# Routed experts behind a graph attention layer: tokens in one wave or in two, with the second wave's routing and the first wave's joining between the expert tiles

### What is the reference?

```python
# x 6250x256; 200000 edges sorted by dst; 4 heads of 64; 6 experts, top 2
h = layernorm(x) @ W                         # graph attention over src -> dst, with self loops
alpha = segment_softmax(leaky_relu(alpha_s[src] + alpha_d[dst]), dst)
x = x + segment_sum(h[src] * alpha, dst) + bias
f = layernorm(x)
rh = relu(f @ router_w1 + router_b1)
p = softmax(rh @ router_w2 + router_b2)      # 6 experts
top_w, top_i = top_k(p, 2); g = softmax(top_w)
h1 = relu(f @ expert_w1[e] + expert_b1[e])
h2 = relu(h1 @ expert_w2[e] + expert_b2[e])
o  = h2 @ expert_w3[e] + expert_b3[e]
x = x + sum over the two chosen experts of g * o
```

### What was edited?

The blocks are split into two waves, 0 to 3 and 4 to 6, each with its own regions of `slot_rows`, its own `expert_rows` tensor, its own list of tiles (33 and 26, together 59, in place of 54). Blocks 0 to 3 are routed ahead of the tiles. The routing of blocks 4, 5 and 6 is cut into stages that stand between the tiles, one block every 5 tiles beginning at tile 1; a wave's token rows are gathered when its tiles are stored, and those of the first wave are added two token tiles at a time between tiles 45 and 58 and stored. Only the second wave's 21 token tiles are joined behind the last tile. Smaller parts of it: normalization moves from VectorE to ScalarE (ACT); the running counts use one scan in place of seven adds; the residual stays in `acc` (no copy by ScalarE); the tile loops are unrolled; the PSUM banks of the transpose and of the two hidden layers go from two each to one each (bank 0, 2, 4), which frees banks 1, 3 and 5 for the router; gathers have room for 4 token tiles in place of 2 blocks.

```diff
-REGION = NW * P + TT
-NT = (2 * NW * P + EXPERTS * (TT - 1)) // TT
+WAVES = ((0, 4), (4, 7))
+REGIONS = [(b1 - b0) * BN + TT for b0, b1 in WAVES]
+WAVE_TILES = [(2 * (b1 - b0) * BN + EXPERTS * (TT - 1)) // TT for b0, b1 in WAVES]
+TILES_AT = [sum(WAVE_TILES[:w]) for w in range(len(WAVES) + 1)]
+NT = TILES_AT[-1]
+LAST_STAGE, SPACING, PICKS = 12, 5, 4
+def first_tile_of(b):
+    w = WAVE_OF[b]
+    return TILES_AT[w - 1] + 1 + SPACING * (b - WAVES[w][0])
+def stages(k):
+    return [(b, k - first_tile_of(b)) for b in range(WAVES[0][1], NB) if 0 <= k - first_tile_of(b) <= LAST_STAGE]
+def joined_at(n):
+    w = WAVE_OF[n // BW]
+    if w + 1 == len(WAVES):
+        return NT
+    wait = 12 if w == 0 else 3
+    return min(NT, TILES_AT[w + 1] + wait + (n - WAVES[w][0] * BW) // 2)
...
 # SyncE
+            def open_wave(w):
...
+                sp.wait_ge(lists_set, w + 1)
+                for e in range(EXPERTS):
...
+                    sp.dma_start(slot_rows[bass.ds(row, TT), :].rearrange("(p s) d -> p (s d)", s=2), zeros).then_inc(filled, 16)
+                sp.wait_ge(filled, 16 * EXPERTS * (w + 1))
...
+            for k in range(-4, NT):
...
+                for b in range(NB):
+                    if stored_at(b) == k:
+                        store_block(b)
+                if k + 4 < NT:
+                    load_tile(k + 4)
+                if k >= 0:
+                    store_tile(k)
...
 # GpSimd
-            pool.wait_ge(expert_out, 16 * NT)
...
+            for b in range(NB):
+                scatter_rows(b)
+            for w, (b0, b1) in enumerate(WAVES):
+                pool.wait_ge(picks_set, w + 1)
+                pool.wait_ge(expert_out, 16 * TILES_AT[w + 1])
+                for n in range(b0 * BW, b1 * BW):
+                    pick_rows(n)
...
 # TensorE
+            for k in range(-2, NT + 1):
+                for b, s in stages(k):
+                    if s == 5:
+                        turn_pe(b, (0, 1))
+                    if s == 6:
+                        turn_pe(b, (2, 3))
+                    if s == 7:
+                        router_pe(b)
+                    if s == 8:
+                        logits_pe(b)
+                    if s == 10:
+                        rank_pe(b)
...
 # VectorE
+            for k in range(-2, NT + 1):
...
+                    take_weights(k + 2, w1_now, ew1, h1_ps, w1_set)
+                if 0 <= k + 1 < NT:
+                    take_weights(k + 1, w2_now, ew2, h2_ps, w2_set)
+                for b, s in stages(k):
+                    if s == 0:
+                        sum_dve(b)
+                    if s == 1:
+                        stats_dve(b)
+                    if s == 2:
+                        aggr_dve(b)
+                    if s == 3:
+                        rstd_dve(b)
+                    if s == 8:
+                        logits_dve(b)
+                    if s == 9:
+                        top_dve(b)
+                    if s == 10:
+                        place_dve(b)
+                    if s == 11 and b + 1 == WAVES[WAVE_OF[b]][1]:
+                        lists_dve(WAVE_OF[b])
+                    if s == 12 and b + 1 == WAVES[WAVE_OF[b]][1]:
+                        picks_dve(WAVE_OF[b])
+                for n in range(NW):
+                    if joined_at(n) == k and k < NT:
+                        join_dve(n)
...
+                    dve.tensor_tensor(og[j % 2].rearrange("p (s d) -> p s d", s=2), bank[6 + j % 2][:, :].rearrange("p (s d) -> p s d", s=2),
                                       eb3[:, bass.ds(e * DIM, DIM)].unsqueeze(1).to_broadcast([P, 2, DIM]), ALU.add).then_inc(og_set, 1)
+            for n in range(NW):
+                if joined_at(n) == NT:
+                    join_dve(n)
```

More of the change, by code:

```diff
@@ L49, with stored_at @@
 TT = 256
-REGION = NW * P + TT
-NT = (2 * NW * P + EXPERTS * (TT - 1)) // TT
-assert NT % 2 == 0 and NT >= 8
-SUM_LINKS, ROUTE_LINKS = 5, 35
+WAVES = ((0, 4), (4, 7))
+WAVE_OF = [w for w, (b0, b1) in enumerate(WAVES) for b in range(b0, b1)]
+REGIONS = [(b1 - b0) * BN + TT for b0, b1 in WAVES]
+SLOTS_AT = [EXPERTS * sum(REGIONS[:w]) for w in range(len(WAVES) + 1)]
+WAVE_TILES = [(2 * (b1 - b0) * BN + EXPERTS * (TT - 1)) // TT for b0, b1 in WAVES]
[13 more added lines that the diff above has]
+    return min(NT, TILES_AT[w + 1] + wait + (n - WAVES[w][0] * BW) // 2)
+def stored_at(b):
+    return min(NT, joined_at(b * BW + BW - 1) + 2)
 def order_edges(nc, block, ctx, src, dst, src_pad, dst_pad, arena, pads, pads_set, edges_copied, bank, load_first_x):
@@ L397, in gnn_moe_program @@
-        at = [10400]
+        yn = [arena[:, (3 + 2 * i) * BN:(5 + 2 * i) * BN] for i in (0, 1)]
+        at = [7 * BN]
         def late(cols):
             at[0] += cols
-            assert at[0] <= ARENA - 2 * BW * DIM
+            assert at[0] <= ARENA
             return arena[:, at[0] - cols:at[0]]
-        pos_all, picked_at, gate_all = late(NW * 2), late(NW * 2).bitcast(i32), late(NW * 2)
-        pos_now, gate_now = [late(2 * BW).bitcast(i32) for i in (0, 1)], [late(2 * BW) for i in (0, 1)]
@@ L407, in gnn_moe_program @@
-        row_count, region_base, both, pos_e, pos_f, hit = late((BW + 1) * EXPERTS), late(EXPERTS), late(42), late(42), late(2 * BW), late(42)
-        tile_no, tile_end, tile_n, tile_e, tile_first, tile_hit = late(NT), late(EXPERTS), late(EXPERTS), late(NT), late(NT), late(NT * EXPERTS)
-        tiles_i, expert_list, start_list, fill_list = (late(n).bitcast(i32) for n in (EXPERTS, NT, NT, EXPERTS))
+        later, ones3 = late(P), late(P)
+        picked = [late(2 * DIM) for _ in range(PICKS)]
@@ new lines, in gnn_moe_program @@
+        xg, xt, h1t, h2t, og = ([late(2 * TT) for _ in (0, 1)] for _ in range(5))
+        pos_all, gate_all = late(NW * 2), late(NW * 2)
+        pos_int, picked_at = late(NW * 2).bitcast(i32), late(NW * 2).bitcast(i32)
+        carry, running, not_first = (late(EXPERTS * (BW + 1)).rearrange("p (e t) -> p e t", e=EXPERTS) for _ in range(3))
+        both, pos_e, hit = late(42), late(42), late(84)
+        region_base = [late(EXPERTS) for _ in WAVES]
+        tile_end, tile_n, tiles_i = late(EXPERTS), late(EXPERTS), late(EXPERTS).bitcast(i32)
@@ L410, in gnn_moe_program @@
+        fill_list = [late(EXPERTS).bitcast(i32) for _ in WAVES]
+        tile_no, tile_e, tile_first = late(max(WAVE_TILES)), late(max(WAVE_TILES)), late(max(WAVE_TILES))
+        beyond, shift, total = late(max(WAVE_TILES) * (EXPERTS - 1)), late(NW * 2), late(NW * 2)
+        expert_list, start_list = late(NT).bitcast(i32), late(NT).bitcast(i32)
         xblk = [column_data[:, i * BW * DIM:(i + 1) * BW * DIM] for i in (0, 1)]
+        w1_now, w2_now = ([column_data[:, 2 * BW * DIM + (2 * n + i) * 512:2 * BW * DIM + (2 * n + i + 1) * 512] for i in (0, 1)] for n in range(2))
@@ L416, in gnn_moe_program @@
         rstd = [sb(f"rstd{i}", BW) for i in (0, 1)]
+        shift3 = [sb(f"shift3_{i}", BW) for i in (0, 1)]
         rsum28 = sb("rsum28", BW * HEADS)
@@ L482, in gnn_moe_program @@
         block = ctx.enter_context(nc.Block())
[L485 to L502, removed]
         @block.sync
@@ L583, in _ @@
             sp.wait_ge(cols_set, STEPS)
[L584 to L587, removed]
+            for b in range(WAVES[0][1] + 2):
+                if b >= 2:
+                    sp.wait_ge(sums_set, b - 1)
                 load_x(sp, b, xblk[b % 2], xblk_in[b % 2])
[L591 to L616, removed]
@@ new lines, in load_tile @@
+            def load_tile(j):
+                w = max(w for w in range(len(WAVES)) if TILES_AT[w] <= j)
+                if j == TILES_AT[w]:
+                    open_wave(w)
+                row = sp.value_load(start_list[0:1, j:j + 1], min_val=SLOTS_AT[w], max_val=SLOTS_AT[w + 1] - TT)
+                if j >= 2:
+                    sp.wait_ge(xt_ps, j - 1)
+                sp.nop(nofuse=True)
+                sp.dma_start(xg[j % 2], slot_rows[bass.ds(row, TT), :].rearrange("(p s) d -> p (s d)", s=2)).then_inc(xg_in[j % 2], 16)
@@ new lines, in store_tile, with store_block @@
+            def store_tile(j):
+                sp.wait_ge(og_set, j + 1)
+                if j >= 1:
+                    sp.wait_ge(expert_out, 16 * j)
+                w = max(w for w in range(len(WAVES)) if TILES_AT[w] <= j)
+                n = j - TILES_AT[w]
+                sp.dma_start(expert_rows[w][n * TT:(n + 1) * TT, :].rearrange("(p s) d -> p (s d)", s=2), og[j % 2]).then_inc(expert_out, 16)
+            def store_block(b):
+                sp.wait_ge(joined, (b + 1) * BW)
+                last = P if b < NB - 1 else LAST_ROWS
+                sp.dma_start(out[b * BN:b * BN + (BW - 1) * P, :].rearrange("(t p) d -> p t d", p=P), token_rows(b)[:, 0:BW - 1, :]).then_inc(stored, 16)
+                sp.dma_start(out[b * BN + (BW - 1) * P:b * BN + (BW - 1) * P + last, :], token_row(b * BW + BW - 1)[0:last, :]).then_inc(stored, 16)
@@ new lines, in _ @@
+            for k in range(-4, NT):
```

(203 more changed lines are left out.)

406 lines of the change are left out of this document (135 added, 271 removed).

### Where does the old version spend its time?

How to read it: one execution, slowest core, us unless ns; L and a number is a source line. 1 busy time by engine, 2 the same in 40 slices (tenths; PEclk the granted TensorE clock), 3 DMA queues, 4 the chain that set the end, 5 groups by cost and what they waited for, 6 DMA issues and landing times. The chain is left out here.

```text
span 2904.9 us, 65385 instructions
## 1 busy us (share of the span) xinstructions
PE 2125.1 (73%) x16788; PEld 1610.1 (55%) x16789; DVE 1714.0 (59%) x5391; ACT 959.9 (33%) x2976; POOL 1827.9 (63%) x1790
## 2 busy tenths in 40 slices
PE   5467777777778778888878888888886445999900
PEld 4345555555556556666656666666664334888700
DVE  5545556556666666666767677768787773222223
ACT  3322223333333333333333334334443332333300
POOL 0277777777777777777777777777773562000076
PEclk9767788878888888888999899989998567999955
DMA  4653333333333333333333333333333223222244
GB/s 154 167 171 104 102 103 104 103 103 104 103 104 102 103 103 103 103 103 102 102 103 101 103 103 101 101 103 103 102 103 90 94 92 107 88 89 87 83 134 131
DMA packets 160994, 309.67 MB, mean 107 GB/s; under 512 B 41504, under 2 KB 89342, under 8 KB 160896
## 3 DMA queue, kind: packets, MB, share of 16 engines
q0 software_dynamic: 84960, 235.58, 29.9%
q1 hardware_dynamic: 64256, 69.35, 7.5%
q10 hardware_dynamic: 11712, 4.01, 0.5%
HBM read 263.10 MB, written 47.31 MB: 107 GB/s over the span
## 5 line engine op out<-in xcount | busy, mean ns | idle before, releaser
L664 POOL DMA_INDIRECT arena<-node_rows,column_data x1568 | 1607.6, 1025 | 569.5 <-issue 477.1
L1003 PE MATMUL bank<-arena 128*128 128x260 f32 x3904 | 1093.1, 430 | 1.1 <-DVE arena L1369 1.1
L1003 PEld LDWEIGHTS bank<-arena 128*128 128x128 f32 x3904 | 812.1, 217 | 211.0 <-DVE arena L1369 83.9
L1369 DVE SCALAR_TENSOR_TENSOR arena<-wexp,arena 128x512 f32<-128x512 f32 x976 | 668.3, 687 | 0.4 <-issue 0.4
L1336 DVE TENSOR_TENSOR_SCAN scan_ring<-flag_ring,bank 32x128 f32<-32x128 f32 x244 | 99.4, 408 | 570.8 <-PE bank L1051 566.0
L1324 DVE TENSOR_TENSOR arena<-iota_b,col_ring 128x512 f32<-128x512 bf16 x488 | 326.5, 669 | 14.9 <-ACT col_ring L772 14.9
L700 POOL DMA_INDIRECT arena<-expert_rows,arena x98 | 102.0, 1041 | 359.6 <-DMA expert_rows<-arena 330.0
L821 ACT ACTIVATE arena<-bank 128x1024 bf16<-128x1024 bf16 x244 | 249.7, 1023 | 216.4 <-PE bank L1025 216.4
L814 ACT ACTIVATE acc<-acc,keep x976 | 260.6, 338 | 181.1 <-DVE acc L1404 106.5
L785 ACT ACTIVATE score_ring<-arena 128x32 f32 x244 | 63.0, 258 | 703.5 <-SPq L566 604.8
L1025 PE MATMUL bank<-ident_b,arena 128*128 128x128 bf16 x1952 | 218.1, 243 | 85.7 <-DVE arena L1324 80.4
(11 more groups left out here) (238 smaller groups left out, 2062.8 us busy)
## 6 DMA issues: line engine op xcount, KB each, us to landing
arena<-node_rows,column_data POOLq DMA_INDIRECT x1568
arena<-slot_rows SPq DMA_DIRECT2D x54, 256.0 KB, 2.6
expert_rows<-arena SPq DMA_DIRECT2D x54, 256.0 KB, 2.0
node_rows<-acc SPq DMA_DIRECT2D x7, 910.0 KB, 10.3
arena<-in_x SPq DMA_DIRECT2D x7, 768.0 KB, 4.8
column_data<-in_x SPq DMA_DIRECT2D x7, 768.0 KB
out_dram<-arena SPq DMA_DIRECT2D x7, 768.0 KB, 4.0
ew<-in_L_ffn_expert_w SPq DMA_DIRECT2D x18, 256.0 KB
```

What stands on the lines that cost most here:

```text
L664: pool.indirect_dma_start(raw(g % SLOTS)[:, j * ROW:(j + 1) * ROW], None, node_rows, bass.IndirectOffsetOnAxis(ap=idx_tab[:, g * TILES + j ...
L1003: last = pe.matmul(bank[6 + v % 2][:, 0:ROW], onehot32(v)[:, j * P:(j + 1) * P], weighted(v)[:, j * ROW:(j + 1) * ROW], start=(j == 0), st ...
L1369: dve.scalar_tensor_tensor(parts[:, q, 0:HEAD_DIM], weight[:, q, :].to_broadcast([P, 2 * HEADS, HEAD_DIM]), CAP, rows[:, q, 0:HEAD_DIM], A ...
```

### How long did it take before?

| what | value |
|---|---|
| median of 3 runs | 2904.88 us (2904.74 to 2908.42) |
| the profiled execution, its time and span | 2906.7 us, span 2904.9 us |
| PE busy | 2125.1 us (73%) |
| DVE busy | 1714.0 us (59%) |
| POOL busy | 1827.9 us (63%) |
| ACT busy | 959.9 us (33%) |
| mean granted TensorE clock | 0.851 |

### What happened to the run time?

Faster: a run takes 3.4% less time than it did.

The changed kernel takes 2806.22 us (median of 4 runs, 2804.08 to 2809.67) against 2904.81 us: a ratio of 0.9659, 95% interval 0.9642 to 0.9676, or 98.6 us less. It lies inside the stated range, 5 us above the stated time. The profiled execution took 2807.04 us, span 2805.3 us.

The account below looks back on a forecast made before the run. No engine fills routing, PE limits the tiles, and joining is 98 gathers with POOL busy 38.8 of 50 us. Removals (-73, -10, -79, -8) and additions (+29, +22, +8, +7) sum to -104: 2801 us, range 2783 to 2825.

Parts of the forecast that it names:

- Routing: Ahead of the tiles: three blocks of serial routing removed, -73 us; the four that stay get shorter, about -10.
- the -10: Four blocks still routed ahead: shorter as normalization leaves DVE and one scan replaces seven adds, about -10 us.
- Router work on TensorE: Tile stage: PE work of three routed blocks goes onto the limiting engine, +22 us; router matmuls 3.3 us a block at full clock.
- Five more tiles: Tile stage: five added tiles at 5.9 us each, +29 us.
- Simpler issue of loads: Tile stage: simpler issue of loads may give back 0.15 us a tile, -8 us.
- Chunks on VectorE: Between tiles: DVE chunks of 4 to 6 us (sum, statistics, lists) delay evictions and through them stores and loads, +8 us.
- Transfers ahead of the loads: SyncE's queue: zeroing the second wave's region ends ahead of its first load, with output stores beside, +7 us.
- Joining: Behind the last tile: keeps 42 of 98 gathers and a tail of some 12 us, -79 us.
- The feared case: Tile stage: gaps drop PE to half clock, 59 tiles at about 10 us, ending near 3,040 us; slower by over 0.2%: 0.03.

### Why was the prediction right?

The main cause of the 99 us is that two stretches that stood alone were moved under the expert tiles: routing of three blocks (68 us with the smaller parts held equal) and joining of four blocks (71 us, held equal too), against 73.5 us that the tiles grew by, a net 65.5 us. With a single wave and all smaller parts kept, the kernel took 2873.3 us; with two waves it takes 2806.2. With two waves but all routing ahead of the tiles it took 2860.6, and with all joining behind them 2858.0. The smaller parts (unrolled loops, normalization on ScalarE, scan, gathers token by token) took another 38 us out: 14.3 in routing, 10.7 in the tiles, 12.8 in joining. Of the 103 us together, 3.7 were lost in the profile's attention stage, which varies by up to 6 us between profiles though its instructions are the same.

That the total came within 5 us is partly luck. In the tile stage the transfers cost 15 us more than forecast, and smaller errors the other way hid most of it: 5 us at the VectorE chunks, 3 at the issue of loads, and 5 in joining.

Point by point:

- **Routing, forecast -73 for three blocks and -10 for the other four; measured -82.3.** Right in sum; three blocks were worth 68 us, and the smaller parts 14.3. The mechanism behind the -10 was only half seen. Taking work from VectorE did shorten a block, but only until GpSimd's scatters became the pace. In the changed kernel's timeline ScalarE normalizes the third and fourth block late, because the 14 scatters of the block two before must land first. GpSimd itself then waits 2.9 to 3.0 us a block for VectorE's slots, so neither engine sets the pace alone: normalized blocks have two buffers, and ScalarE, VectorE and GpSimd (17.4 to 20.7 us for 14 scatters) wait for one another in turn. No run gave them a third buffer.

```profile
2289.94 3.55 ACT L881 ACTIVATE arena<-acc,shift,rstd 128x256 f32<-128x256 f32 x7 [10.22 <-DMA slot_rows<-arena]
...
2310.96 3.55 ACT L881 ACTIVATE arena<-acc,shift,rstd 128x256 f32<-128x256 f32 x7 [5.19 <-DMA slot_rows<-arena]
```

- **Router work on TensorE, forecast +22; measured +21.** From the transpose of tile 7 (2389.06) to that of tile 23 (2502.88) are 113.8 us; 16 plain tiles are 89.9 and one wait for a load was 2.8, which leaves 21.1 for three blocks. The pieces stand between the tile's own matmuls without a gap, here one block's router matmuls in 3.0 to 3.2 us, where they took 5.3 in the routing stretch at half clock (0.57):

```profile
2408.74 1.89 PE L1204 MATMUL bank<-ew,arena 128*128 x8
2410.47 3.17 PE L1122 MATMUL bank<-arena,rw 128*128 128x448 f32 x8
2413.47 0.60 PE L1186 MATMUL bank<-ident,arena 128*128 128x128 f32 x4
```

  With all routing put ahead of the tiles, the tile stage was 24.2 us shorter and routing 77.5 us longer. Besides the 21 us, the tiles pay for this routing through late loads: 2.8 us at the load of x and 2.4 at the lists, both told below.

- **Five more tiles, forecast +29; measured +28**, five at 5.62 us.

- **Simpler issue of loads, forecast -8; measured -10.7** (tile stage of 54 tiles, 324.2 us before and 313.5 with one wave). Before, every second tile from tile 10 on waited some 0.4 us for its rows. The timelines show where the time went, before and then after; that the unrolled loops did it is argued, as no run unrolled them alone: from the end of VectorE's eviction to the store 0.36 us against 0.03, and from the store to the next load 1.87 us against 1.11.

```profile
2608.52 0.69 DVE L1594 TENSOR_TENSOR arena<-bank,eb 128x512 f32<-128x512 f32 x1 [3.69 <-PE bank L1151]
2609.57 0.36 SPq L616 DMA_DIRECT2D expert_rows<-arena  x1
2611.44 0.34 SPq L609 DMA_DIRECT2D arena<-slot_rows  x1
...
2614.25 0.63 PE L1131 MATMUL bank<-ident,arena 128*128 128x128 f32 x4 [0.41 <-DMA arena<-slot_rows]
```

```profile
2583.54 0.69 DVE L1666 TENSOR_TENSOR arena<-bank,eb 128x512 f32<-128x512 f32 x1 [3.54 <-PE bank L1204]
2584.26 0.32 SPq L631 DMA_DIRECT2D expert_rows<-arena  x1
2585.37 0.34 SPq L623 DMA_DIRECT2D arena<-slot_rows  x1
...
2588.77 0.60 PE L1186 MATMUL bank<-ident,arena 128*128 128x128 f32 x4
```

- **Chunks on VectorE, forecast +8; measured about 3.** This term was too large. Sums and statistics of 4 to 5 us fit where VectorE had waited 3.5 us a tile anyway, with a second output buffer as slack. Only the computing of the lists shows: it made the eviction late, and through store and load tiles 26 and 27 took 2.4 us more than plain ones. The two waits for ranks are 0.6 us, which are within the 21 us above.

```profile
2516.83 0.69 DVE L1666 TENSOR_TENSOR arena<-bank,eb 128x512 f32<-128x512 f32 x1 [0.65 <-issue]
2517.55 0.33 SPq L631 DMA_DIRECT2D expert_rows<-arena  x1
...
2518.66 0.34 SPq L623 DMA_DIRECT2D arena<-slot_rows  x1
...
2521.30 0.66 PE L1186 MATMUL bank<-ident,arena 128*128 128x128 f32 x4 [1.37 <-DMA arena<-slot_rows]
```

- **Transfers ahead of the loads, forecast +7 for the zeroing of the second wave's regions and the output stores; measured about +15 for these two, and +22 with two things that no term held.** This was the step that was mis-sized. The opening of the second wave cost 9.9 us (7.58 of waiting and then matmuls at half clock), and the output stores 5.2 of the 7.4 us by which tiles 49 to 58 were slower than plain ones: with the stores behind the last tile 2.2 us were left, with all joining behind it 0.4. The gathers and adds took 1.8 of it. The load of x for the last block cost 2.8, and small waits elsewhere 1.6; neither was in the forecast. Output stores of 896 KB were counted as running beside the tiles; but SyncE issues them in the same queue ahead of a load that has under 1 us to spare (a load issued at 2585.37 that takes 2.8 us, for a transpose at 2588.77). The two loads behind output stores were issued 2.3 and 3.1 us after the tile's store, where 1.1 is usual, and landed in 4.9 and 3.7 us, where the median is 2.8 (loads with no bulk transfer ahead of them took up to 4.0 us in places). The load behind x was issued 2.4 us after the store and landed in 5.9. With the zeroing issued four tiles earlier and all output stores behind the last tile, the kernel took 2794.1 us, 12 us less (11 by the tile stage). How much of the slower landing comes from the queue's order and how much from the bytes alone is not shown, as no run issued the stores from another queue. The Trainium skill, DMA: Bandwidth & Descriptors, section Queues, rings and completion order, says that each DMA engine takes the descriptors of one ring in order. The trace agrees with it at the load issued right behind the 874 KB of x, which took 5.90 us from its issue at 2392.57 to its landing.

- **Joining, forecast -79; measured -83.8.** The gathers left behind the last tile are 42 of 98, as said. The tail behind the last gather is also shorter, 9.7 us against 14.4, because one token tile is left to add and not a block. The gathers started 1.26 us apart on average, where it was 1.35 before; that is 3.5 us of the 83.8. Joining the first wave between the tiles saved 58.7 us at the end and cost 6.4 us in the tiles.

The feared case, TensorE at half clock between tiles, came only in the first 7 us of the stage and after two single waits, in about 8 us of work (from 2569.7 and from 2714.0); elsewhere up to the last tile the clock stayed at 1.00 and plain tiles stood 5.62 us apart, with single PSUM banks. 59 tiles did not slow.

### What carries over to other kernels?

When two stages with different limits stand one behind the other, moving the one that leaves TensorE idle under the one that fills it costs TensorE's own share of the moved work (21 us here, and 5 us of late loads) and saves its whole length (68 us), as long as the other engines' pieces fit the time in which they wait for each tile. Price the transfers of the moved work separately: a bulk store, a bulk load or a fill issued ahead of a just-in-time load in the same queue delays that load, and here that cost 22 us where 7 had been forecast, and more than all VectorE chunks together (3 us). To see how much the restructuring gives and how much its smaller parts, run it once with a single wave and compare stretches, not only times.

### What did the runs show of the hardware?

TensorE's clock fell after a single wait in a full stage. In stretches around the opening of the second wave (stretch, us, then busy time of PE, PEld, DVE, ACT and POOL, granted clock, DMA share, GB/s), it is granted fully while PE is busy, then 0.84 over the wait, 0.50 in the 3.3 us after it, and 1.00 again 6 us after work resumed:

```profile
2556.00:2562.00 6.00, 6.00 (x31) 5.11 (x29) 1.54 (x3) 2.27 (x5) 0.00 (x0) 1.00 0.41 156
2562.00:2569.70 7.70, 0.18 (x1) 0.00 (x0) 1.54 (x3) 0.00 (x0) 0.00 (x0) 0.84 0.52 183
2569.70:2573.00 3.30, 3.24 (x10) 2.79 (x11) 0.00 (x0) 0.60 (x1) 0.00 (x0) 0.50 0.32 91
2573.00:2576.00 3.00, 3.00 (x13) 2.53 (x12) 0.00 (x0) 0.84 (x2) 0.00 (x0) 0.82 0.00 0
2576.00:2579.00 3.00, 3.00 (x17) 2.65 (x16) 0.95 (x2) 1.44 (x3) 0.00 (x0) 1.00 0.00 0
```

The Trainium skill, TensorE: Matmul & The Clock Gate, section What's actually happening, has the gate set by how busy PE has been recently, between 2.4 and 1.2 GHz; the rows agree. The length of the wait alone did not decide it: after the wait of 2.10 us that ends at 2713.76 the clock was 0.50, and after one of 2.80 us that ends at 2398.51 it stayed at 1.00.

```profile
2398.50:2401.00 2.50, 2.48 (x14) 2.26 (x15) 2.47 (x2) 1.58 (x3) 0.00 (x0) 1.00 0.29 102
...
2714.00:2717.00 3.00, 3.00 (x10) 2.46 (x9) 1.72 (x4) 0.60 (x1) 1.76 (x3) 0.50 0.77 234
```

The same wait does not always end the same way either. In the kernel with the zeroing earlier and the stores last, the wait before the same tile was 2.75 us, the clock was 0.67 and then 0.76 in the 6 us after it, and the next tile came 8.02 us later in place of 6.34:

```profile
2400.00:2403.00 3.00, 3.00 (x13) 2.48 (x12) 2.97 (x2) 1.57 (x3) 0.00 (x0) 0.67 0.20 76
2403.00:2406.00 3.00, 3.00 (x12) 2.55 (x11) 0.36 (x1) 1.11 (x3) 0.00 (x0) 0.76 0.03 8
```
